# Paced GpSimd sums of the down weights, reordered TensorE work in tiles 3, 4 and the even tiles, and an earlier bank read

**Trace summary.** How to read it: one execution, slowest core, us unless ns; L and a number is a source line. 1 busy time by engine, 2 the same in 40 slices (tenths; PEclk the granted TensorE clock), 3 DMA queues, 4 the chain that set the end, 5 groups by cost and what they waited for, 6 DMA issues and landing times.

```text
span 3362.8 us, 56392 instructions; the slowest of 8 cores (3348.8 to 3362.8 us)
## 1 busy us (share of the span) xinstructions
PE 3132.2 (93%) x16646; PEld 1471.3 (44%) x16646; DVE 2524.1 (75%) x4875; ACT 1352.5 (40%) x1796; POOL 86.9 (3%) x73
## 2 busy tenths in 40 slices
PE   1386799999999999999999999999999999999998
PEld 0132344444444444444444444444444444444444
DVE  3575777787778777777877787778777877787774
ACT  5664333333343333334333333334334333433342
POOL 2111300000000000000000000000000000000000
PEclk9697899999999999999999999999999999999999
DMA  9786334434444443344444433444344344433433
GB/s 296 244 234 166 68 77 97 86 79 90 98 96 87 94 98 72 87 99 98 85 90 98 82 82 88 97 101 88 88 98 88 79 88 97 101 86 90 97 77 75
DMA packets 766314, 347.89 MB, mean 103 GB/s; under 512 B 722753, under 2 KB 722882, under 8 KB 763714
## 3 DMA queue, kind: packets, MB, share of 16 engines
q1 hardware_dynamic: 754290, 276.13, 37.8%
q0 software_dynamic: 11728, 68.16, 6.4%
HBM read 135.47 MB, written 33.55 MB: 50 GB/s over the span
## 4 chain that ended last, share of the span: by engine, by line
PE 73%; DVE 10%; issue 6%; DMA 5%; SPq 4%; ACT 2%; DVEq 0%; POOL 0%; ACTq 0%; POOLq 0%
PE pF L744 23%; PE pF L756 23%; PE pF L832 15%; PE pS L698 6%; PE pF L841 3%; SPq L461 3%; DVE hst L1438 2%; DMA expT<-exp 2%; PE pS L775 1%; DVE pS L1522 1%; DVE xr L1504 1%; DMA xqT<-rows_b 1%; DMA wd<-wgT 1%; PE pF L791 1%; DVE h_sb L1432 1%
## 5 line engine op out<-in xcount | busy, mean ns | idle before, releaser
L756 PE MATMUL pF<-wu,xqT 128*128 128x512 fp8e4 x4032 | 956.8, 380 | 14.1 <-DVE h_sb L1432 7.6
L744 PE MATMUL pF<-wg,xqT 128*128 128x512 fp8e4 x4032 | 956.7, 380 | 8.3 <-ACT gsb L1142 8.3
L1142 ACT ACTIVATE gsb<-pF,xst 128x512 f32<-128x512 f32 x510 | 350.1, 687 | 979.1 <-PE pF L744 965.1
L1432 DVE SCALAR_TENSOR_TENSOR h_sb<-pF,xst,gsb 128x512 f32<-128x512 f32 x504 | 376.6, 747 | 343.0 <-ACT gsb L1142 195.1
L744 PEld LDWEIGHTS pF<-wg,xqT 128*128 128x128 bf16 x4032 | 395.3, 98 | 487.0 <-issue 14.0
L756 PEld LDWEIGHTS pF<-wu,xqT 128*128 128x128 bf16 x4032 | 385.0, 98 | 436.7 <-issue 22.3
L1077 ACT ACTIVATE exp<-pS,nmax 128x384 bf16<-128x384 f32 (+1 forms) x512 | 280.4, 573 | 363.7 <-DVE nmax L1526 348.3
L1061 ACT ACTIVATE h_sb<-h_sb,decode 128x1024 f16<-128x1024 f32 x183 | 262.2, 1433 | 213.5 <-DVE h_sb L1469 211.8
L1438 DVE TENSOR_REDUCE hst<-h_sb 128x1 f32<-128x512 f32 x512 | 345.9, 676 | 0.2 <-DVE wu L1299 0.2
L832 PE MATMUL pF<-wd,hqT 128*128 128x512 fp8e4 x1440 | 344.8, 379 | 0.0
L1526 DVE TENSOR_REDUCE nmax<-pS 128x1 f32<-128x384 f32 (+1 forms) x512 | 281.3, 549 | 55.0 <-DVE pS L1518 0.5
(11 more groups left out here) (187 smaller groups left out, 2546.9 us busy)
## 6 DMA issues: line engine op xcount, KB each, us to landing
xb<-x SPq DMA_DIRECT2D x64, 512.0 KB, 3.7
xr<-x SPq DMA_DIRECT2D x64, 512.0 KB, 4.9
y<-xr SPq DMA_DIRECT2D x122, 256.0 KB, 2.8
wd<-wdT POOLq DMA_DIRECT2D x12, 1024.0 KB, 9.9
wide<-wgT POOLq DMA_DIRECT2D x5, 2048.0 KB, 26.6
wide<-wuT POOLq DMA_DIRECT2D x5, 2048.0 KB, 21.2
small<-wdT POOLq DMA_DIRECT2D x16, 512.0 KB, 5.7
expT<-exp SPq DMA_TRANSPOSE x512, 2.3
```

Of the source, the lines that this page charges most:

```text
L744: mm = e.matmul(out=bank(2 * n + 2), lhsT=xqT[x_buffer(t)][:, k * 128:(k + 1) * 128], rhs=wg_sb[:, k, n * 512:(n + 1) * 512], start=(k == ...
L756: mm = e.matmul(out=bank(2 * n + 3), lhsT=xqT[x_buffer(t)][:, k * 128:(k + 1) * 128], rhs=wu_sb[:, k, n * 512:(n + 1) * 512], start=(k == ...
L1142: e.activation(out=g_sb[n % 2][:], in_=source, func=AF.Silu, scale=xst[t % 3][:, 25:26]).then_inc(Ss, 1)
L1432: e.scalar_tensor_tensor(out=h_sb[:, n * 512:(n + 1) * 512], in0=source, scalar=xst[t % 3][:, 26:27], in1=g_sb[n % 2][:], op0=OP.mult, op1 ...
```

**Timings so far.**

| | us |
|---|---|
| median of 3 runs | 3365.43 (3362.68 to 3379.43) |
| the profiled execution | 3364.39 |
| its span on the slowest core (core 3) | 3362.8 |
| spans of the 8 cores | 3348.8 to 3362.8 |
| TensorE matmuls busy | 3132.2 (93%) |
| VectorE busy | 2524.1 (75%) |
| ScalarE busy | 1352.5 (40%) |
| GpSimd busy | 86.9 (3%) |
| mean granted clock of TensorE on core 3 | 0.979 |
| GpSimd's eight sums of 128x2048 | 3.8 to 4.3 each, between 357.85 and 417.0 |

**Reference program.**

```python
def _weight_quant(w):
    scale = 1.0 / jnp.clip(jnp.mean(jnp.abs(w)), 1e-05)
    wq = jnp.clip(jnp.round(w * scale), -1.0, 1.0) / scale       # -1, 0, 1 times a mean
    return w + jax.lax.stop_gradient(wq - w)
def _act_quant(x):
    scale = 127.0 / jnp.clip(jnp.max(jnp.abs(x), axis=-1, keepdims=True), 1e-05)
    xq = jnp.clip(jnp.round(x * scale), -128.0, 127.0) / scale
    return x + jax.lax.stop_gradient(xq - x)
def _bitlinear(x, w):
    return jnp.einsum('bsi,oi->bso', _act_quant(x), _weight_quant(w))

# x: 16 x 4096 x 1024; w_gate, w_up: 4096 x 1024; w_down: 1024 x 4096
xn = _layernorm(x)
ffn = _bitlinear(_silu(_bitlinear(xn, w_gate)) * _bitlinear(xn, w_up), w_down)
# attention: layer norm again, projection to qk and v, 8 heads of 64, windows of 128 with
# one window on either side, rotary turns with scales, softmax, times v, then w_out
x = x + attention(xn) + ffn
```

**Patch.** GpSimd's sums: each 128x2048 operation becomes four of 128x512, `t3` and `t2` each by block in tile 3, `t4` in tile 4, and the overwrite of `b12` in tile 5, each block behind one of the tile's eight products. `half_down`'s loop is written out: the projection's first half now follows value 0, and its second half value 5. In `down_b` the last attention product stands ahead of value 7. In odd tiles `read_bank` "P6" stands ahead of `row_max` 5.

```diff
@@ gpsimd_engine
             e.wait_ge(Vwd, 32)
+            e.wait_ge(Tsim, 16)
             e.wait_ge(Vy, 2)
-            for i in range(2):
-                lo = 4 * i
-                e.tensor_tensor(out=diff3[:, lo:lo + 4, :], in0=wd_sb[:, 8 + lo:12 + lo, 512:1024],
-                                in1=wd_sb[:, lo:lo + 4, 512:1024], op=OP.subtract, saturate=False).then_inc(Pt, 1)
-            e.wait_ge(Tsim, 16)
-            e.wait_ge(Pt, 2)
-            ... (diff2, in two operations)
+            for k in range(8):
+                e.wait_ge(Vp, 25 + k)
+                e.tensor_tensor(out=t3(k), in0=b22(k), in1=b12(k), op=OP.subtract,
+                                saturate=False).then_inc(Pt, 1)
+                e.wait_ge(Pt, 2 * k + 1)
+                e.tensor_tensor(out=t2(k), in0=t3(k), in1=b11(k), op=OP.add,
+                                saturate=False).then_inc(Pt, 1)
             e.wait_ge(Tu, 32)
-            e.wait_ge(Pt, 4)
-            ... (diff4, in two operations)
+            e.wait_ge(Pt, 16)
+            for k in range(8):
+                e.wait_ge(Vp, 33 + k)
+                e.tensor_tensor(out=t4(k), in0=b21(k), in1=t2(k), op=OP.subtract,
+                                saturate=False).then_inc(Pt, 1)
             e.wait_ge(Tout, 3)
-            ... (columns 512 to 1024 of wd_sb's first 8 blocks, in two operations)
+            for k in range(8):
+                e.wait_ge(Vp, 41 + k)
+                e.tensor_tensor(out=b12(k), in0=b22(k), in1=t2(k), op=OP.subtract,
+                                saturate=False).then_inc(Pt, 1)
@@ down_a
                 if p == 0:
-                    e.wait_ge(Pt, 8)
+                    e.wait_ge(Pt, 24)
@@ down_b
+                if p == 0:
+                    e.wait_ge(Pt, 32)
...
                 run(1, rest16["b"], rest_l, 12, 16)
+                add_attention(1, b, 0).then_inc(Td, 1)
                 values(tp, 7)
-                add_attention(1, b, 0).then_inc(Td, 1)
@@ the loop over tiles, TensorE
                 if t <= 4:
-                    for s in range(12):
-                        half_down(t - 3, shares[s] // 2, shares[s + 1] // 2)
-                        if s < 4:
-                            scores(tp, s + 4)
-                        if s >= 4:
-                            values(tp, s - 4)
+                    for s in range(4):
+                        half_down(t - 3, 4 * s, 4 * s + 4)
+                        scores(tp, s + 4)
+                    values(tp, 0)
                     project(t + 1, 0)
+                    for s in range(4):
+                        values(tp, s + 1)
+                        half_down(t - 3, 4 * s + 16, 4 * s + 20)
+                    values(tp, 5)
                     project(t + 1, 1)
+                    values(tp, 6)
+                    values(tp, 7)
@@ the loop over tiles, VectorE
-                row_max(tp, 5)
                 if first:
                     read_bank(p, "P6", 0, 1, 1)
+                row_max(tp, 5)
```

More of the change, by code:

```diff
@@ L631, in gpsimd_engine @@
             e.wait_ge(Vwd, 32)
+            e.wait_ge(Tsim, 16)
             e.wait_ge(Vy, 2)
-            for i in range(2):
-                lo = 4 * i
-                e.tensor_tensor(out=diff3[:, lo:lo + 4, :], in0=wd_sb[:, 8 + lo:12 + lo, 512:1024],
-                                in1=wd_sb[:, lo:lo + 4, 512:1024], op=OP.subtract, saturate=False).then_inc(Pt, 1)
-            e.wait_ge(Tsim, 16)
-            e.wait_ge(Pt, 2)
[L639 to L642, removed]
-            e.wait_ge(Tu, 32)
-            e.wait_ge(Pt, 4)
[L645 to L648, removed]
-            e.wait_ge(Tout, 3)
[L650 to L654, removed]
+            for k in range(8):
[5 more added lines that the diff above has]
+                                saturate=False).then_inc(Pt, 1)
+            e.wait_ge(Tu, 32)
+            e.wait_ge(Pt, 16)
[3 more added lines that the diff above has]
+                                saturate=False).then_inc(Pt, 1)
+            e.wait_ge(Tout, 3)
+            for k in range(8):
+                e.wait_ge(Vp, 41 + k)
+                e.tensor_tensor(out=b12(k), in0=b22(k), in1=t2(k), op=OP.subtract,
+                                saturate=False).then_inc(Pt, 1)
         def tensor_engine(e):
```

**Forecast.** The prediction took TensorE, 93% busy, to bound the kernel nearly everywhere, so only its idle time could be won. Its terms, 13 + 6 + 3 + 11 = 33 us, took 3365.4 to 3332 us, range 3320 to 3350.

**Outcome.** The kernel now needs 1.5% less time.

| | before | after |
|---|---|---|
| median, us | 3364.05 (4 runs) | 3318.27 |
| ratio | | 0.9853, 95% interval 0.9816 to 0.9890 |
| profiled execution, us | 3364.39 | 3318.14 |
| slowest core's span, us | 3362.8 (core 3) | 3316.6 (core 4) |
| mean span of the 8 cores, us | 3355.0 | 3312.6 |

The account below looks back on a forecast made before the run.

Parts of the forecast that it names:

- Short sums free VectorE: Tile 3 and its end: short GpSimd sums, each behind a product, leave no stall over about 1 us; 13 us gained.
- one operation of 3.60 us: Tile 3: a VectorE operation on 128x2 elements, overlapped by GpSimd's long sums, held back the products; about 7.6 us together.
- a second pair: End of tile 3: long GpSimd sums stretch the three query turns to 5.90 us behind a late projection read; 8.1 us.
- the two waits: Tile 3 and its end: TensorE's 6.24 and 6.43 us waits with slow groups behind vanish but for 2.5 us; 13 us.
- 6 for exponentials: Tiles 3 and 4: projection halves among the values fill waits for transposed exponentials, 3 us in each tile.
- 2.5 us of wait: Tile 4's start: this much stays, as the turned order still leaves up's first group behind the queries.
- The bank read: Odd tiles: the read ends before TensorE asks, winning 11 of 13.0 us waited in 31 places, 0.42 each.
- the head-5 exponential: Odd tiles: it comes later, with room to spare; in the rival case it costs 0.5 us in each of 31 tiles.
- The even tiles and the end: Attention product ahead of value 7 fills short exponential waits and part of the last tile's 4.6 us; 3 us.
- The way to the other side: Short sums lose 24 us and later head-5 exponentials 15, giving 3371 us; chance of slower by over 0.5%: 0.03.

**Why the prediction had the places of the gain and was too small by 13 us.**

The forecast was 33 us of gain, to 3332 with a range of 3320 to 3350; measured were 45.8 us, to 3318.27, 1.7 us below the range. The main cause of the gain is that two fixed kinds of TensorE idle time went: in tiles 3 and 4, 24.8 of the 42.4 us by which the mean span fell, and in the odd tiles of the pairs 15.2. Each was shown by a part put alone into the kernel before: GpSimd's short sums alone took 14.5 us out of tiles 3 and 4, the new order of the down product and the projection halves among the values 8.2 us, and VectorE's read of the bank, put ahead of head 5's row maximum and nothing else changed, 16.0 us out of the odd tiles (ratio 0.9960, 0.9948 to 0.9973).

**Short sums free VectorE: right in kind, incomplete.** The forecast read the stalls of VectorE's two-input operations as waits for GpSimd's long ones. In the trace of before, an operation on 128x2 elements at 361.79 us lasted 3.68 us, where it takes 0.16 with GpSimd idle, and ended at 365.47; GpSimd's pair of sums ended at 357.85 + 7.61 = 365.46. After, the same operation lasts 1.08 us and still ends with GpSimd's. The Trainium skill, page "SBUF — State Buffer", section "Who interferes with whom", says that a VectorE instruction with two SBUF inputs contends with a GpSimd instruction that reads SBUF, and that the contention on the ports they share is an exclusive lock. The trace agrees: the two ends lie 0.01 us apart. What the forecast left out is that operations with one wide input were held too. It named one operation of 3.60 us as what held back tile 3's products, but three stood behind each other, of 3.68, 3.60 and 4.13 us, the last with one wide input (0.81 us after). And with the short sums alone the wait of 6.43 us at tile 4's start fell to 1.56: 3.62 us came from the query turns that the forecast counted, 1.24 from a one-input scaling of `h_sb` that it did not. (The long sums at tile 3's end, a second pair in the forecast's words, are the last of four pairs.)

**Tiles 3 and 4, 19 us forecast, 24.8 measured: mis-sized.** The forecast had 13 us for the two waits and 6 for exponentials. On core 3 the stage gave 23.0 us, and the rows say of what: the waits of 6.24 and 6.43 us went whole, the waits for exponentials in tiles 3 and 4 fell by 5.0, and matmul groups that ran at the lower clock behind idle time lost 5.5 us that came back (the excess of each group over its usual length: 1.35 and 1.68 us behind the two waits, 0.88 in the next gate group, 1.6 in three groups of tile 3's down product). That makes 23.2. By the mean of the 8 cores the 24.8 us are 11.5 of the two waits, 6.0 of waits for exponentials, as forecast, and 7.3 in neither. Two terms were off: 2.5 us of wait were expected to stay at tile 4's start and none did, and the cost of the lower clock was taken only from the two groups right behind the waits, 3.0 us, where core 3's rows show 5.5. With the sums alone 1.56 us of that wait stayed; only with the earlier projection as well did it go. With the projection moved and the long sums kept it even was 6.65 us, for VectorE's query turns then met GpSimd's long operations in full and took 9.35 us. The two parts need each other there.

**The bank read, 11 us forecast, 15 to 16 measured: mis-sized, and the clearest miss.** The change moves VectorE's read of the bank ahead of a row maximum, so that TensorE no longer waits for it in the odd tiles. The step that failed is the price: the forecast took the 13.0 us of the waits view, 0.42 each in 31 places, and cut it to 11. From start to start the group behind the read came 0.50 us late in an ordinary odd tile, of which the profile's row calls 0.34 a wait, and 0.86 in some: odd tiles went from 49.30 or 49.66 to 48.80 us. The Trainium skill, page "Perfetto Trace Analysis", section "Tensor Engine Instruction (MATMUL, LD_WEIGHTS)", says that the profiler estimates a TensorE instruction's end and doesn't observe it. The trace agrees so far as the wait, counted from such an end, is 0.16 us short of the shift between starts. That the head-5 exponential could come later at no cost was right: with the read moved alone, TensorE's waits for exponentials on core 3 were 32.6 us in 25 places, against 40.4 in 30.

**The even tiles and the end, 3 us forecast, about 4.6 in the two profiles: right in kind, and not a fixed sum.** The excess of the even tiles is a wait for head 7's exponential that some cores have in some executions. It was 4.4 us by mean in one profile of before and 3.0 in another, 1.3 to 1.8 in three kernels that didn't touch it, 2.9 in the whole change without it, and 0.0 and 0.8 in the two that put the attention product ahead of value 7 and left the rest whole or as before. Alone the product made 0.9990 (0.9978 to 1.0002), and the mean span, over 7 executions against 13, fell by 2.0 us. So the forecast's 3 us are about what the product is worth, and the larger gain between the two profiles is in part the first one's chance.

**The slowest core.** The forecast subtracted a mean gain from a time that is that of the slowest core. The mean span fell by 42.4 us and the slowest by 46.2: before, core 3 with 9.1 us of even-tile excess was 7.8 us above the mean, after, the slowest was 4.0 above. So the forecast's 33 us miss, by stage, 5.8 in tiles 3 and 4, 4.2 in the odd tiles, 1.6 in the even ones and the end, less 2.3 for a later start, and 3.8 from mean to slowest: 46. Most of the 3.8 is luck of the two executions: by the mean of the executions the slowest core lay 6.1 us above the mean in before (13 executions, those beside the parts) and 5.0 after (3). The product ahead of value 7 can't be shown to be the cause of the rest: put alone into the kernel before, it left the distance at 6.0.

**The way to the other side didn't come.** The forecast's strongest rival had the 32 short sums lose 1 us in each of 24 chunks. VectorE's operations were caught by the short sums, 1.1 us at a time, but no product came late in tiles 3 and 4. Tile 5 paid 0.7 us: it took 49.6 us after and 48.9 with the bank read alone, and 50.1 with the short sums alone where before had 49.3.

**What to carry to other kernels.**

An operation on an engine that shares a path with another is priced by how long it can hold the other up, not by its own busy time: eight GpSimd operations of 3.8 to 4.3 us, 0.9% of the span together, cost 14.5 us, and the same work in 32 pieces of 1.1 us, each behind one of VectorE's products, cost 0.7 us. Whether the shorter length or the placing did more was not tested. Price a wait that repeats in every tile by the distance between starts and compare it with the same pair of groups where nothing waits; the wait that a row shows can be a third too small. Behind an idle stretch look at the lengths of the next groups as well, for the lower clock makes a wait dearer than it reads: here groups behind waits of 6.2, 6.4 and 2.9 us took 5.5 us more than their usual lengths.

**What the runs showed of the hardware beyond that.**

Work on VectorE that comes earlier can take longer: with the projection moved and the long sums kept, the three query turns began at 404.99 us, 1.1 us behind the start of GpSimd's long pair, and took 9.35 us, more than the 5.90 us of before, where they began at 413.25 in the middle of that pair (408.42 to 417.01).

The holding goes both ways. Of GpSimd's pair in the kernel before, the first sum took 3.82 us; the second, which began at 412.20 while VectorE's one-input scaling of `h_sb` was running (410.81 to 413.33), took 4.81.

Not every operation of VectorE is held: the product at 360.20 us of before, with one tensor from PSUM and one from SBUF, took its usual 0.75 us while GpSimd was in the middle of a sum, and in the kernel after, the statistics of the layer norm (one input, 128x512) took 0.68 us beside a short sum, as they did before with GpSimd idle.

The even tiles' excess was 4.4 or 3.0 us in the kernel before and 1.3 with the bank read moved alone, but three kernels that left the odd tiles alone show 0.8 to 1.8, so whether the shorter odd tiles lower it stays open.
